# Attention with a mixture of experts on one core: a new order of the queues, and two unread products in each attention body

## The edit

The same work is issued in another order on TensorE, VectorE and ScalarE, and each attention body has two more keep_busy products (384 columns, into bank Ta), one behind P·V of tile 0 (not in body 0; body 7 had and has its own) and one behind P·V of tile 1 (not in body 7). In particular:

- TensorE's queue in a middle body becomes: pT 0, **step 3 of n**, post 1, pT 1, scores of tile 1, **step 5, step 4**, P·V of tile 0, **keep_busy**, pT 2, step 6, pT 3, **post 4 of m - 1**, post 2, P·V of tile 1, **keep_busy, step 7**, scores of tile 0 of n, steps 0 and 1 of f, post 3, step 2 of f.
- Step 3 is drained by ACT, no longer by DVE. Post 1 writes its second head to M0, no longer to M1, so step 4 and no longer step 5 waits for DVE to have read it.
- Post 4 signals by a semaphore of its own (ranks_pe), and post 2, no longer post 1, waits for DVE to have read the ranks (x_free).
- DVE takes the residual update first in a body, then the sum of part 0 and the maxima of units 2 and 3, and only then the statistics of f; the placing moves behind the scaling of the rows; the reciprocal of den goes ahead of the drain of step 7. In body 7 parts 0 and 1 of the table move up.
- ACT drains step 3 in front of the squares of part 0, step 5 ahead of the exponential of unit 2 and step 4 behind it; at the end of a body it takes lnT ahead of the exponential of unit 0, and cT and step 2 ahead of that of unit 1. The mask moves ahead of the copy oT.
- Body 7's own keep_busy products go to M0, and the count of rows there to M1.

The core of the diff:

```diff
         def heads_out(m):
-            return (S_ps[:, 1024:1280], M0[:, 0:S]) if m == B - 1 else (O_ps[:, S:2 * S], M1[:, 0:S])
+            return (S_ps[:, 1024:1280], M0[:, 0:S]) if m == B - 1 else (O_ps[:, S:2 * S], M0[:, 0:S])
...
         def dve_body(v, b, first=False, second=False, last=False, ahead=True):
-            if not last:
-                dve_prep(v, n, 3)
-            if not first and not second:
+            if last:
                 dve_place(v, after(m, -1))
             if not first:
                 dve_x2(v, m)
+            if last:
+                dve_table(v, 0, 0)
             if not last:
                 dve_ss(v, n, 0)
+            dve_max(v, b, 2)
+            dve_max(v, b, 3)
             if ahead:
                 dve_stats(v, f)
             if last:
-                dve_table(v, 0, 0)
+                dve_table(v, 0, 1)
             if not last:
                 dve_ss(v, n, 1)
-            dve_max(v, b, 2)
-            dve_max(v, b, 3)
-            if not last:
                 dve_keys(v, n, 0)
             if not first:
                 dve_xf(v, m)
             if last:
-                dve_table(v, 0, 1)
                 dve_table(v, 0, 2)
+            if not first and not second and not last:
+                dve_place(v, after(m, -1))
             if not last:
                 dve_keys(v, n, 1)
             dve_split(v, b)
+            dve_den(v, b, 0)
             if not last:
                 dve_prep(v, n, 7)
             if last:
                 dve_table(v, 0, 3)
-            dve_den(v, b, 0)
...
         def act_prep(s, n, step):
+            if step == 3:
+                wait(s, pv_done, lin(n, UNITS, -UNITS))
+                nc.scalar.copy(kvq[q][:, CT + 1, :], M1[:, 0:3 * D]).then_inc(m1_out, 1)
+                return
...
         def act_body(s, b, first=False, second=False, last=False, ahead=True):
             act_pT(s, b, 0)
             if not last:
+                act_prep(s, n, 3)
                 act_sq(s, n, 0)
+            act_pT(s, b, 1)
+            act_split(s, b)
+            if not last:
+                act_prep(s, n, 5)
+            act_exp(s, b, 2)
+            if not last:
                 act_prep(s, n, 4)
-            act_pT(s, b, 1)
-            if not last:
-                act_prep(s, n, 5)
                 act_sq(s, n, 1)
-            act_split(s, b)
-            act_exp(s, b, 2)
             act_exp(s, b, 3)
...
+            if ahead:
+                act_mask(s, f)
             act_oT(s, b)
-            if not last:
-                act_exp(s, n, 0)
             if ahead:
                 act_prep(s, f, 0)
             if not last:
-                act_exp(s, n, 1)
+                act_exp(s, n, 0)
             if ahead:
                 act_prep(s, f, 1)
                 act_prep(s, f, 2)
-                act_mask(s, f)
+            if not last:
+                act_exp(s, n, 1)
...
         def pe_post(t_, m, step):
             if step == 1:
                 t_.wait_ge(oT_ready, lin(m, 1, 1))
-                t_.wait_ge(x_free, lin(m, 1, 1))
+                wait(t_, router_done, lin(m, 5, 1 - 5))
...
             if step == 2:
                 t_.wait_ge(xf_done, lin(m, 1, 1))
+                t_.wait_ge(x_free, lin(m, 1, 1))
...
         def pe_body(t_, b, first=False, second=False, last=False, ahead=True):
             pe_pT(t_, b, 0)
-            if not first and not second:
+            if last:
                 pe_post(t_, after(m, -1), 4)
-            if last:
                 t_.wait_ge(before_done, 2 * EARLY)
-                nc.tensor.matmul(M0[:, 0:E], ones[:], before[:], start=True, stop=True).then_inc(counted, 1)
-            if not last:
-                pe_prep(t_, n, 4)
+                nc.tensor.matmul(M1[:, 0:E], ones[:], before[:], start=True, stop=True).then_inc(counted, 1)
+            if not last:
+                pe_prep(t_, n, 3)
             if not first:
                 pe_post(t_, m, 1)
             pe_pT(t_, b, 1)
+            pe_scores(t_, b, 1)
             if not last:
                 pe_prep(t_, n, 5)
-            pe_scores(t_, b, 1)
+                pe_prep(t_, n, 4)
             pe_pv(t_, b, 0)
             if last:
-                keep_busy(M1, 1)
+                keep_busy(M0, 1)
+            elif not first:
+                keep_busy(Ta, 1)
             pe_pT(t_, b, 2)
             if not last:
                 pe_prep(t_, n, 6)
...
             pe_pT(t_, b, 3)
...
+            if not first and not second and not last:
+                pe_post(t_, after(m, -1), 4)
             if not first:
                 pe_post(t_, m, 2)
+            pe_pv(t_, b, 1)
             if not last:
+                keep_busy(Ta, 1)
                 pe_prep(t_, n, 7)
-            pe_pv(t_, b, 1)
-            if not last:
                 pe_scores(t_, n, 0)
+            if ahead:
+                pe_prep(t_, f, 0)
+                pe_prep(t_, f, 1)
             if not first:
                 pe_post(t_, m, 3)
             if ahead:
-                for step_ in range(4):
-                    pe_prep(t_, f, step_)
+                pe_prep(t_, f, 2)
```

More of the change, by code:

```diff
@@ L296, in build @@
         post_pe = sem("post_pe")
+        ranks_pe = sem("ranks_pe")
         oT_ready = sem("oT_ready")
@@ L656, in dve_prep @@
             wait(v, prep_pe, lin(n, 8, step + 1))
-            if step == 3:
-                wait(v, pv_done, lin(n, UNITS, -UNITS))
-                ins = nc.vector.tensor_copy(kvq[q][:, CT + 1, :], M1[:, 0:3 * D])
             if step == 7:
@@ L813, in dve_table @@
                 v.wait_ge(counted, later + 1)
-                chain(nc.vector.tensor_copy(counts[:], (M0, x_ps(B - 1))[later][:, 0:E]))
+                chain(nc.vector.tensor_copy(counts[:], (M1, x_ps(B - 1))[later][:, 0:E]))
                 if later:
@@ L998, in act_prep @@
             q = par(n)
-            wait(s, prep_pe, lin(n, 8, step + 1))
+            wait(s, prep_pe, lin(n, 8, {4: 6, 5: 5}.get(step, step + 1)))
             if step == 0:
@@ L1057, in act_oT @@
             s.wait_ge(pv_done, lin(b, UNITS, UNITS))
-            wait(s, post_pe, lin(b, 4, 1 - 4))
+            wait(s, post_pe, lin(b, 3, 1 - 3))
             nc.scalar.copy(oT[:], O_ps[:, 0:S]).then_inc(oT_ready, 1)
         def act_xf(s, m):
-            s.wait_ge(post_pe, lin(m, 4, 2))
+            s.wait_ge(post_pe, lin(m, 3, 2))
             nc.scalar.copy(xfT[:], x_ps(m)[:, 0:S]).then_inc(xfT_ready, 1)
@@ L1095, in act_body @@
             if ahead:
-                act_prep(s, f, 0)
+                act_prep(s, f, 1)
+                act_prep(s, f, 2)
             if not last:
                 act_exp(s, n, 1)
-            if ahead:
-                act_prep(s, f, 1)
-                act_prep(s, f, 2)
-                act_mask(s, f)
         @block.scalar
@@ L1111, in _ @@
             act_prep(s, 0, 2)
+            act_prep(s, 0, 3)
             act_sq(s, 0, 0)
+            act_prep(s, 0, 5)
             act_prep(s, 0, 4)
-            act_prep(s, 0, 5)
             act_sq(s, 0, 1)
@@ L1124, in _ @@
             act_exp(s, 0, 0)
+            act_prep(s, 1, 2)
             act_exp(s, 0, 1)
-            act_prep(s, 1, 2)
             act_body(s, 0, first=True)
@@ L1199, in pe_prep @@
             if step in (4, 5):
-                if step == 5:
+                if step == 4:
                     wait(t_, x2_ready, lin(n, 2, 1 - 4))
-                if step == 4:
                     t_.wait_ge(m1_out, lin(n, 4, 1))
@@ L1298, in pe_post @@
                 nc.tensor.matmul(at[:, E:2 * E], ones[:], picks[:, 0, :], start=False, stop=False)
-                ins = nc.tensor.matmul(at[:, E:2 * E], ones[:], before[:], start=False, stop=True)
+                nc.tensor.matmul(at[:, E:2 * E], ones[:], before[:], start=False, stop=True).then_inc(ranks_pe, 1)
+                return
             ins.then_inc(post_pe, 1)
@@ L1341, in pe_body @@
             if last:
-                keep_busy(M1, 1)
+                keep_busy(M0, 1)
             pe_pT(t_, b, 3)
             if last:
-                keep_busy(M1, 1)
+                keep_busy(M0, 1)
+            if not first and not second and not last:
+                pe_post(t_, after(m, -1), 4)
             if not first:
                 pe_post(t_, m, 2)
-            if not last:
-                pe_prep(t_, n, 7)
             pe_pv(t_, b, 1)
             if not last:
+                keep_busy(Ta, 1)
+                pe_prep(t_, n, 7)
                 pe_scores(t_, n, 0)
+            if ahead:
+                pe_prep(t_, f, 0)
+                pe_prep(t_, f, 1)
             if not first:
@@ L1369, in _ @@
             t_.wait_ge(ld_prep, PREP_LOADED)
-            for step in range(6):
+            for step in (0, 1, 2, 3, 5, 4):
                 pe_prep(t_, 0, step)
@@ L1383, in _ @@
             t_.wait_ge(setup_v, 3)
-            for step in range(4):
+            for step in range(3):
                 pe_prep(t_, 1, step)
```

16 lines of the change are left out of this document (9 added, 7 removed).

## The computation

```python
ln = layernorm(layernorm(x)); xn = layernorm(ctx)              # per batch
q  = ln @ Wq.T;  k, v = split(concat([xn @ Wkv.T, ln @ Wlkv.T]))
attn = softmax(mask(rmsnorm(q) * SCALE @ rmsnorm(k).T))        # 2 heads, 256 x 768
x  = x + (attn @ v) @ Wo.T + bo
xs = layernorm(x)
w, sel = top_k(distance(xs, centroid), 2); w = softmax(w)      # 8 experts, 2 for each row
x  = x + sum_e w[e] * ((silu(xs @ Wg[e] + bg[e]) * (xs @ W1[e] + b1[e])) @ W2[e] + b2[e])
```

## The kernel as it stood

| | us |
|---|---|
| median of 3 runs | 322.71 (321.23 to 325.44) |
| profiled execution | 322.91 |
| its span | 321.0 |
| PE busy | 251.8 (78%) |
| DVE busy | 219.1 (68%) |
| ACT busy | 173.6 (54%) |
| POOL busy | 177.9 (55%) |

### Profiler output for the unedited kernel

How to read it: one execution, slowest core, us unless ns; L and a number is a source line. 1 busy time by engine, 2 the same in 40 slices (tenths; PEclk the granted TensorE clock), 3 DMA queues, 4 the chain that set the end, 5 groups by cost and what they waited for, 6 DMA issues and landing times. The chain is left out here.

```text
span 321.0 us, 6902 instructions
## 1 busy us (share of the span) xinstructions
PE 251.8 (78%) x1736; PEld 192.1 (60%) x1736; DVE 219.1 (68%) x729; ACT 173.6 (54%) x408; POOL 177.9 (55%) x247
## 2 busy tenths in 40 slices
PE   5978869779677977797797695888889999999400
PEld 3535636556545745556465463777778998989300
DVE  4567946866969669878775776577856776667343
ACT  2518756565576486476575363355456666666200
POOL 5494703643885857859748553627753443434421
PEclk9999988968999799997999989899999999999855
DMA  6803220220240500500302211301222222121082
GB/s 174 244 29 85 66 86 2 81 72 0 73 115 0 155 31 0 178 5 7 135 2 59 86 33 29 76 27 33 75 62 57 60 56 60 50 61 35 20 291 101
DMA packets 18016, 22.55 MB, mean 70 GB/s; under 512 B 3357, under 2 KB 13462, under 8 KB 17984
## 3 DMA queue, kind: packets, MB, share of 16 engines
q1 hardware_dynamic: 14176, 15.14, 16.9%
q0 software_dynamic: 2656, 5.47, 5.1%
q10 hardware_dynamic: 1152, 1.57, 1.3%
HBM read 15.65 MB, written 6.80 MB: 70 GB/s over the span
## 5 line engine op out<-in xcount | busy, mean ns | idle before, releaser
L609 POOL DMA_INDIRECT results<-kvq x39 | 38.2, 979 | 49.8 <-DVE kvq L964 46.4
L1037 ACT ACTIVATE prob<-sm,negmax 128x768 f32<-128x768 f32 x32 | 29.9, 934 | 30.8 <-DVE negmax L693 30.8
L693 DVE CUSTOM_DVE_ANT_0 sm<-S_ps,mbias,nrq 128x768 f32<-128x768 f32 x32 | 31.2, 1013 | 11.3 <-PE S_ps L1234 6.5
L510 POOL DMA_INDIRECT sorted_rows<-rows_out,pos x32 | 32.3, 1010 | 10.2 <-issue 8.2
L1431 PE MATMUL O_ps<-w_parts,hT_hi 115*128 x114 | 31.9, 348 | 3.9 <-DVE kvq L964 3.2
L1242 PE MATMUL Ta<-eye,prob 128*128 128x128 f32 x96 | 18.7, 308 | 12.6 <-ACT prob L1037 12.2
L958 DVE TENSOR_TENSOR hT_lo<-M,hT_hi 114x384 fp32r<-114x384 f32 x39 | 21.7, 557 | 9.4 <-ACT hT_hi L1153 9.2
L525 POOL TENSOR_TENSOR rms<-ssf,neghalf 128x8 f32<-128x8 f32 x16 | 26.6, 1665 | 1.3
L1431 PEld LDWEIGHTS O_ps<-w_parts,hT_hi 115*128 115x128 f32 x114 | 21.4, 188 | 9.5 <-issue 9.1
L1261 PE MATMUL O_ps<-pT,kvq 128*64 128x128 f32 x384 | 24.7, 278 | 2.7 <-ACT xfT L1064 2.2
L1198 PE MATMUL M<-wqkv_l,lnT 128*128 128x384 f32 x32 | 15.5, 579 | 13.8 <-ACT lnT L1002 10.5
(11 more groups left out here) (236 smaller groups left out, 768.5 us busy)
## 6 DMA issues: line engine op xcount, KB each, us to landing
w_in<-in_w SPq DMA_DIRECT2D x8, 342.0 KB
w_last<-in_w_last SPq DMA_DIRECT2D x8, 342.0 KB
kvq<-sorted_rows SPq DMA_DIRECT2D x39, 65.0 KB, 1.9
cs<-in_ctx SPq DMA_DIRECT2D x8, 192.0 KB, 4.6
w_in<-in_w SPq DMA_DIRECT2D x8, 172.5 KB
sorted_rows<-pad_row POOLq DMA_DIRECT2D x8, 130.0 KB, 3.9
xs<-in_x SPq DMA_DIRECT2D x8, 128.0 KB, 3.5
kvq<-results SPq DMA_DIRECT2D x4, 256.0 KB, 5.0
```

The source lines that it names most:

```text
L510: nc.gpsimd.indirect_dma_start(out=sorted_rows[:, :], out_offset=bass.IndirectOffsetOnAxis(ap=pos[q][:, TOP * t + k:TOP * t + k + 1], axis=0),
L609: nc.gpsimd.indirect_dma_start(out=results[:, :], out_offset=bass.IndirectOffsetOnAxis(ap=xt[q].bitcast(U32)[:, D + 1:ROW], axis=0), in_=y ...
L693: nc.vector.tensor_tensor_reduce(out=sm[q][:], in0=S_ps[:, h * NK:(h + 1) * NK], in1=mbias[par(b)][:, (S, 0)[h]:(S, 0)[h] + NK], scale=nrq ...
L1037: nc.scalar.activation(prob[q][:], sm[q][:], ACT.Exp, bias=negmax[:, q:q + 1], scale=-1.0, accum_out=den[:, u:u + 1]).then_inc(prob_ready, 1)
```

## A guess before measuring

It took handoffs between engines as the bound, no engine being full. From 322.9 us, seven stretches gave -8.0, the last stretch -1.05 and one clock fall +0.5, making 314.4 us; range 311 to 320.

## Timing with the edit

Faster: a run takes 2.8% less time than it did.

The changed kernel took 313.70 us (median of 10 runs, 313.08 to 315.63), the kernel before 323.02 in the same comparison (321.23 to 327.67): a ratio of 0.972, 95% interval 0.968 to 0.976. The profiled execution took 314.81 us with a span of 312.8. Of the twelve executions on record, seven had a mean granted clock of 0.956 to 0.963 and took 313.08 to 314.18 us, and five, the profiled one among them, had 0.941 to 0.946 and took 314.81 to 315.63.

The account below looks back on a forecast made before the run.

Parts of the forecast that it names:

- A steady body: One middle attention body, from first scores to the next first scores: 20.80 us instead of 21.85.
- The first product: Unread product behind P·V of tile 0: ends inside the wait for the latents' keys and costs nothing.
- the second: Unread product behind P·V of tile 1, ahead of step 7: its 0.68 us lies on the path.
- Body 0: First attention body, without post 1 and residual update: loses, taking 20.5 us instead of 17.93.
- The ping-pong of post 4: Rank products, VectorE's multiply, post 2 and the xfT copy ahead of P·V of tile 1: a new wait costing 0.69 us.
- one fall, 0.5: Allowance of 0.5 us in the sum for one small remaining fall of TensorE's clock.
- the clean body: Stretch 109.31 to 131.16 of the kernel before: 21.85 us at a granted clock of 1.00.
- The last stretch: Last batch's first scores to first expert tile: 1.05 us shorter, with table part 1 fitting ahead of GpSimd's rstd; bounds 0.4 and 1.1.
- Rival 1: TensorE's clock falls as often as before, giving back 4.3 us: 318.7 us; chance 0.22.
- Rival 2: GpSimd or VectorE becomes the bound, 1 us in each of five steady bodies: 319.4 us; chance 0.15.
- Rival 3: The run of transposes, step 6 to post 2, brings a clock fall in each body: 331 us; chance 0.06.
- Rival 4: The change doesn't keep the clock and needn't: same time as forecast, 4.8 us lower without the second product; no separate chance.

Follow-up runs that it names:

- experiment 2: Changed kernel without the second unread product (behind P·V of tile 1), the first kept: 310.17 us, ratio 0.960.
- experiment 3: Changed kernel without the first unread product (behind P·V of tile 0), the second kept: 313.22 us, ratio 0.974.
- experiment 4: Changed kernel with the unread product behind P·V of tile 1 written twice, the first product kept: 317.83 us, ratio 0.987.
- experiment 1: Changed kernel without either unread product in bodies 0 to 6, queues otherwise kept: 309.76 us, ratio 0.962.
- experiment 9: Changed kernel with body 0 alone in the old order and without its unread product, step 3 staying on ACT: 311.67 us, ratio 0.961.
- experiment 10: Changed kernel without the two unread products in bodies 0 to 6 and with step 7 ahead of P·V of tile 1: 303.21 us, ratio 0.938.
- experiment 11: Changed kernel without unread products in bodies 0 to 6, step 7 ahead of P·V, body 0 in old order, two more products in body 7: 301.80 us.
- experiment 6: Changed kernel with post 4 ahead of the transposes of unit 3 instead of behind them: 313.85 us, ratio 0.972.
- experiment 8: Kernel before, in its old order, with an unread product in each of its two longest waits: 317.98 us, ratio 0.987.
- experiment 7: Changed kernel with three more unread products, one ahead of body 0 and two in body 7: 313.65 us, ratio 0.972.

## Review

### Why the prediction came true, and where its steps did not

**The body: right.** A steady body was to take 20.80 and takes 20.61 to 20.85; the positions along it are those forecast, to within 0.2 us. The first product is hidden and the second exposed, as worked out (experiments 2 to 4: 0 and 0.7, with 0.68 forecast).

**Body 0: right without a fall, wrong by its clock.** A loss of 2.57 was forecast (20.5 for 17.93), and experiment 3 shows the 20.53 itself. Of the 2.60 the second product is 0.68, step 7 behind P·V 0.68 and the order of steps 4 and 5 and the maxima 0.95 (experiments 1, 9, 10 and 11); 0.28 stays with the old order of experiment 9, where step 3 is still on ACT. The profiled run took 1.27 more because the clock fell behind the wait of 1.14 us at 26.94: step 3, at 28.05, took 1.49, where it took 0.81 in experiment 1 behind the same wait.

**Two terms were mis-sized.** The ping-pong of post 4, put at 0.69, measures 0.14 (experiment 6). The start without it, 16.49, left out that xfT is queued behind the copies of unit 3 on ACT, wherever post 4 stands. Body 1, without ranks, shows it in the kernel after too: P·V of tile 1 waits 1.08 us for xfT and starts at 16.88, and the body took 20.52, not 20.39. And "one fall, 0.5" was too little for the profiled execution: two falls cost 1.27 in body 0 and 0.74 in the last stretch (25.36 against 24.62 with the same code in experiment 1), 2.0 together. The reading that the stretches with a fall had waits no longer than the clean body's was a little off as well: their waits for lnT were 1.57 to 2.16 us, 1.57 in the clean one.

**The last stretch: wrong.** It was to lose 1.05 and lost 0.10. The load no longer holds up the centring, as forecast: it starts at 172.99 without a wait. But then comes this, in the timeline of VectorE in body 7 of the kernel after:

```profile
180.75 1.02 DVE L691 CUSTOM_DVE_ANT_0 sm<-S_ps,mbias,nrq 128x768 f32<-128x768 f32 x1 [1.87 <-PE S_ps L1238]
...
182.63 0.15 DVE L823 COPY ends<-tab 128x1 f32<-128x1 f32 x1
...
183.78 0.74 DVE L730 TENSOR_SCALAR rows_out<-xb,mv,rstd 128x254 f32<-128x254 f32 x2
```

And in the timeline of GpSimd after, a row of the body from 105.49 and one of body 7:

```profile
114.62 0.22 POOL L454 TENSOR_SCALAR var<-mv 128x2 f32<-128x2 f32 x1 [0.36 <-DVE mv L721]
...
182.32 0.73 POOL L457 TENSOR_TENSOR rstd<-var,neghalf 128x2 f32<-128x2 f32 x1
```

The maxima wait 1.87 us for scores of tile 1 that ran at the lower clock (1.22 us for one, at 177.14, instead of 0.69), so part 1 of the table comes after them and ends 0.7 us after rstd (183.05): the update of the rows waits for the table instead of the other way round. With a smaller fall the stretch takes 24.62 (experiment 1) or 24.67 (experiment 3, window below), though the clock was 0.97 in one and 0.88 in the other. So in these runs a fall there cost time only where it pushed the table behind rstd.

```profile
166.05:190.72 24.67, 18.96 (x130) 12.05 (x131) 16.72 (x79) 10.71 (x23) 13.21 (x21) 0.88 0.15 51
```

That is a gain of 0.8 instead of 1.05. In experiment 1 part 1 of the table fits ahead of rstd, as forecast, but the update itself starts no earlier: 15.79 behind the first scores, 15.48 before, since rstd starts 0.25 later (14.97 and 14.72). The 24.41 of experiment 11 is the 24.4 forecast, with rstd at 14.59.

**What the sum did not hold.** The expert stage took 120.09 us after and 121.00 before. The same code takes 120.21 and 120.91 in other runs here (experiments 11 and 1), so I put it down to the run; that is not shown. In all, the bodies 1 to 6 came out 0.56 under the forecast, body 0 1.3 over, the last stretch 0.95 over against a fall of 0.5 in the sum, the expert stage 0.9 under: in the profiled execution the misses cancel to 0.4 us over the forecast, which is luck. The median is 0.7 under it; most executions had a higher mean clock than the profiled one.

**The rivals.** Rival 1 (falls as before) fell: bodies 1 to 6 have a clock of 1.00. Rival 2 (VectorE or GpSimd) fell: no body is above 20.85 but body 0, step 6 starts at 14.24, and GpSimd takes up rstd's work at 114.62 on VectorE's release, after 0.36 us of idling, so the router's weights were not in its way. Rival 3 fell: the run of transposes kept the full clock in bodies 1 to 6 of the kernel after, and in experiment 1 with no product in it. That speaks against what the Trainium skill, "TensorE: Matmul & The Clock Gate", Part 4, says of transposes, that the higher clock does not engage for them; here the measurement decides, for keeping that clock. That a run of transposes alone would raise it, no run here shows. Rival 4, which gives the same time as the forecast, was right: the new order needs no products. By it the kernel without the second one would take 4.8 less than 314.4, so 309.6; experiment 2 measured 310.17 and experiment 1, without either, 309.76. By the medians the difference is 3.5 and 3.9 rather than 4.8, so the 309.6 is met in part because 314.4 was too high; by the stretches it is 4.8 (seven times 0.69).

**Where the 9.3 us came from.** The old order with the clock kept takes 318.0 (experiment 8), so about 5 of them are the clock. The new order without products takes 309.8 (experiment 1), another 8.2. The second product gives back 3.9. These medians come from three sets of runs on different chips, and the interval of each ratio is about 1% to either side, so a split is good to 2 or 3 us; the stretches of the profiles, which differ by 0.1 or less between kernels with the same body and clock, go the same way: 152.88 before, 147.35 in experiment 8, 139.57 in experiment 1, and 145.64 after, where 4.8 of the last step (seven times 0.69) is the second product and 1.27 the fall in body 0.

### What to carry to other kernels

Here an unread product was worth its time only in a wait that is longer than it, and only where the clock fell without it; take it out again after a new order has removed the wait. When a step moves on a path, ask where its drain now stands: step 7 and its copy cost 0.7 us in each body merely by standing behind P·V instead of beside it. The first and the last body of a pipeline lack a part of the work that the order was made for: body 0 alone won 0.95 us by keeping its old order, and for the last body no other order was tried.

### What the runs showed of the hardware that was not expected

The same wait brings a fall of the clock in one run and not in another: TensorE's 1.14 us ahead of 26.94 in body 0 was followed by a clock of 0.64 in the kernel after, while experiment 1 waited as long at that place and kept 1.00. The next wait of that body, ahead of P·V of tile 1, does the same: experiments 2 and 7 fell there, behind 1.02 us, the one without and the other with a product ahead of the body, and experiment 1 did not, behind 1.03. The rows of P·V in experiment 1 and then 2:

```profile
38.60 1.53 PE L1265 MATMUL O_ps<-pT,kvq 128*64 128x128 f32 x24 [1.03 <-ACT pT L1047]
...
38.91 2.59 PE L1265 MATMUL O_ps<-pT,kvq 128*64 128x128 f32 x24 [1.02 <-ACT pT L1047]
```

Waits about as long, 0.92 ahead of the scores in the middle body shown above and 1.08 in body 1, brought no fall: bodies 1 to 6 stayed at 1.00. What decides between the two is not shown.
